# The last stage by single tiles instead of pairs: attention of one tile between its neighbours' output part and front

## The chip, the core and the metric

The kernel runs on one core of a Trainium2 chip. The metric is the time of the slowest (here the only) core in microseconds of device time. Engines: TensorE (PE; its weight loads are PEld), VectorE (DVE), ScalarE (ACT), GpSimd (POOL) and SyncE (SP, which issues DMAs). Each engine takes its instructions strictly in the order of its own program and waits at semaphores for the others.

## What is computed

Two layers on x of 8 batches x 256 tokens x 256 channels. The change touches the second layer alone, the last stage of the program:

```
x = x + expert_ffn(pooled)                          # x2 (shared part) + two routed rows a token, gathered by GpSimd
y = layernorm(x + relu(x Wd + bd) Wu + bu) * g + b  # adapter, weights chosen by batch
q, k, v = bitlinear(y)       # rms norm, times g, rounded to integers of 127 / row maximum, ternary weights
att = softmax(causal(q k^T / 4)) v                  # 16 heads of 16 channels
x = x + bitlinear(att)                              # output projection, again by row integers
x = x + fp8(x W_cat[id] + b_cat) W_f8^T + bias      # category product, fp8 rounding, fp8 product
```

## The kernel before, in words

A tile is two batches, 512 tokens; there are 4 tiles. A `Stream` holds the buffers and four of the eight PSUM banks for one tile; there are two streams. The stages ahead of the last one (conditioning, scan, pooling, routing, experts) are not touched.

The last stage is a loop `Fori(0, PAIRS)` of two turns on TensorE, VectorE and ScalarE. A turn treats two tiles, u = 0 and 1, side by side: `picked` (DVE: the routed rows weighted and summed), `adapter`, `attention` (quantization and projection of Q, K, V, then the attention steps, then the output projection) and `last_ffn` (category product, fp8 rounding, fp8 product, last sum). The order on each engine is the order in which the functions write it down; nothing is rescheduled.

The attention of a tile has NM = 12 steps, six a batch: two narrow ones (128 x 128 scores, 8 heads) and four wide ones (256 keys, 4 heads). A step m is:

- TensorE `logits` (L2134 causal mask, L2141 scores) into banks 0 and 1;
- VectorE `maxima` (L1656), in a narrow step also `less_maxima` (L1666);
- ScalarE `probs_out`: exponentials, one of 1,024 columns in a narrow step (L966), four of 256 in a wide one (L972);
- TensorE `transposed` (L2153), four 128 x 128 blocks for each of two banks, into bank 2 of a stream;
- a copy of each to SBUF: the even bank on VectorE (L1675), the odd one on ScalarE (L980);
- TensorE `weighted` (L2171), probabilities times V; after the last step of a query block a copy (L984), `heads_rows` (L2192) and `quotients` (L1682, L1684).

The loop over m takes both streams in turn: after `probs_ready` of (m, u) come the logits of m + 1, the transposes of m, and the weighted sum of the half-step before, which is the other stream's. While one tile's scores go through VectorE and ScalarE, TensorE works for the other.

Everything outside the attention steps is done in lockstep too, each small operation for u = 0 and then for u = 1. Lines: routed sum L1538, L1540, turned L2063, x L1544; adapter L1774, L2079, L2083, L916, L920, statistics L1173, root L924; quantization L929, L930 (squares and root), L1571, L1574, L1599, L942; integers turned L2097, copied L949; row scale spread L2113 and copied L954; output integers copied L1002; category product L1774 and bias L1721, fp8 rounding L1144 to L1148, fp8 copy L1009, last sum L1734. L1774 is the helper `add_up` and stands for many products.

A square root and an exponential need different function tables of ScalarE; the compiler puts an `ACT_TABLE_LOAD` where the function needed is not in the table loaded. VectorE and ScalarE wait at each own result that the next instruction reads (`step`, with `wait=False` in the paired helpers, where the other stream's operation goes between).

SyncE fetches x2, adapter and category weights for the next turn and stores the outputs; GpSimd gathers the routed rows.

## Time and profile before

| | us |
|---|---|
| median of 3 runs | 1290.62 (1283.96 to 1292.0) |
| profiled execution | 1290.51 |
| its span, first to last instruction | 1288.6 |
| last stage (871.8 to 1288.6) | 416.8 |

Busy over the whole span: TensorE 1012.8 us (79%), VectorE 773.7 (60%), ScalarE 499.0 (39%), GpSimd 68.9 (5%). Mean granted TensorE clock 0.878 of full speed. Such a share is an average over stages with different limits, so a stage is read by itself: a table of windows shows what each engine did in a stretch and what clock it had, a timeline shows the instructions of all engines in order of start, with the idle time ahead of each in brackets and the instruction that ended it.

### The profile page before, as it was taken

How to read it: one execution, taken by the hardware profiler on the slowest of the kernel's cores; microseconds unless marked ns; L12 is line 12 of the kernel's file. 1: busy time of each engine (PE TensorE's matmuls, PEld its weight loads, DVE VectorE, ACT ScalarE, POOL GpSimd, SP SyncE). 2: the span in 40 equal slices, each digit the busy share in tenths (PEclk: the TensorE clock that was granted, in tenths of full speed). 3: DMA queues.
4: the chain of work that ended last, by engine and by line, in shares of the span. 5: the costliest groups of instructions: out<-in, count | busy, mean ns of one | idle time of the engine just before them, and what ended most of it. 6: DMA issues, size and time to landing. Idle time of an engine off the chain costs nothing.

```text
span 1288.6 us, 16483 instructions
## 1 busy us (share of the span) xinstructions
PE 1012.8 (79%) x5282; PEld 603.3 (47%) x5283; DVE 773.7 (60%) x1484; ACT 499.0 (39%) x849; POOL 68.9 (5%) x77
## 2 busy tenths in 40 slices
PE   3996784879985859899899999994389954369964
PEld 1683232365942314644466666644157633236742
DVE  5665998453639994253232222226967776877876
ACT  1314685133036872311122222213437732356761
POOL 0000000000000000035000000045000000000000
PEclk9998787889987878899899999997679975678987
DMA  6000000124050002026111111155200002000000
GB/s 249 1 1 1 1 1 1 65 84 145 20 226 0 1 1 82 17 93 266 58 45 45 45 45 45 45 149 183 72 1 2 2 1 68 0 1 1 2 1 33
DMA packets 38410, 67.55 MB, mean 52 GB/s; under 512 B 8610, under 2 KB 28995, under 8 KB 36803
## 3 DMA queue, kind: packets, MB, share of 16 engines
q1 hardware_dynamic: 28930, 45.27, 10.6%
q0 software_dynamic: 3792, 16.26, 3.4%
q10 hardware_dynamic: 5616, 5.11, 1.2%
q8 instruction: 39, 0.64, 0.2%
q14 instruction: 33, 0.26, 0.1%
HBM read 44.73 MB, written 21.89 MB: 52 GB/s over the span
## 4 chain that ended last, share of the span: by engine, by line
PE 60%; DVE 26%; issue 7%; ACT 5%; SPq 2%; DVEq 0%; DMA 0%; ACTq 0%
PE psum L1774 38%; PE psum L1827 4%; PE psum L2141 3%; PE psum L2153 3%; DVE expert_w L1237 3%; DVE arena L1237 2%; PE psum L2014 2%; SPq L546 1%; PE psum L2171 1%; PE psum L2037 1%; PE psum L2134 1%; DVE arena L1323 1%; ACT expert_w L972 1%; DVE expert_w L1323 1%; PE psum L2022 1%
## 5 line engine op out<-in xcount | busy, mean ns | idle before, releaser
L1774 PE MATMUL psum<-expert_w,arena 128*128 x624 | 216.4, 490 | 4.2 <-DVE arena L1525 2.3
L1774 PEld LDWEIGHTS psum<-expert_w,arena 128*128 128x128 f32 x624 | 113.0, 191 | 51.9 <-issue 43.9
L1516 DVE SCALAR_TENSOR_TENSOR arena<-arena,psum 128x512 f32<-128x512 f32 x39 | 26.8, 687 | 129.1 <-ACT arena L895 129.1
L2097 PE MATMUL psum<-ident_b,arena 128*128 128x128 bf16 x64 | 7.4, 287 | 79.9 <-DVE arena L1041 61.8
L1774 PE MATMUL psum<-arena,w_in 128*128 128x512 f32 (+1 forms) x72 | 50.1, 841 | 15.2 <-DVE arena L1311 15.2
L905 ACT ACTIVATE arena<-psum 128x256 f32<-128x256 f32 x39 | 15.0, 384 | 118.8 <-PE psum L1774 118.8
L895 ACT ACTIVATE arena<-psum 128x512 f32<-128x512 f32 x39 | 23.3, 598 | 68.9 <-PE psum L1774 68.9
L1774 PE MATMUL psum<-arena,expert_w 128*128 128x512 f32 (+1 forms) x112 | 42.8, 542 | 7.0 <-DVE arena L1713 3.9
L1237 DVE SCALAR_TENSOR_TENSOR arena<-zpad_a,vecs,arena 128x512 f32<-128x512 f32 (+1 forms) x54 | 37.1, 746 | 17.3 <-ACT zpad_a L805 17.3
L1520 DVE SCALAR_TENSOR_TENSOR arena<-arena,psum 128x512 f32<-128x512 f32 x39 | 26.8, 688 | 32.3 <-PE psum L1774 32.3
L2097 PEld LDWEIGHTS psum<-ident_b,arena 128*128 128x128 bf16 x64 | 5.6, 129 | 83.0 <-DVE arena L1041 63.1
L1237 DVE SCALAR_TENSOR_TENSOR expert_w<-zpad_b,vecs,expert_w 128x512 f32<-128x512 f32 (+1 forms) x54 | 36.9, 748 | 9.3 <-ACT zpad_b L805 9.3
L1774 PE MATMUL psum<-expert_w 128*128 128x256 f32 (+1 forms) x144 | 39.6, 427 | 1.4 <-ACT expert_w L879 1.4
L1656 DVE TENSOR_REDUCE small_a<-psum 128x4 f32<-128x1024 f32 (+1 forms) x24 | 29.4, 1225 | 18.0 <-PE psum L2141 17.0
L1656 DVE TENSOR_REDUCE small_b<-psum 128x4 f32<-128x1024 f32 (+1 forms) x24 | 29.4, 1225 | 16.6 <-PE psum L2141 15.5
L1774 PEld LDWEIGHTS psum<-arena,w_in 128*128 128x128 f32 (+1 forms) x72 | 16.1, 244 | 45.3 <-issue 23.1
L1774 PE MATMUL psum<-expert_w,w_in 128*128 128x512 f32 (+1 forms) x72 | 37.2, 649 | 0.0
L1774 PEld LDWEIGHTS psum<-arena,expert_w 128*128 128x128 f32 x112 | 23.1, 210 | 25.5 <-issue 23.6
L1495 DVE SCALAR_TENSOR_TENSOR arena<-arena,psum 128x512 f32<-128x512 f32 x16 | 11.0, 688 | 37.6 <-ACT arena L889 37.6
L889 ACT ACTIVATE arena<-psum 128x512 f32<-128x512 f32 x16 | 9.6, 597 | 60.7 <-PE psum L1774 60.7
L1774 PEld LDWEIGHTS psum<-expert_w 128*128 128x128 f32 x144 | 27.2, 190 | 11.3 <-issue 8.4
L972 ACT ACTIVATE arena<-psum,small_a 128x256 f32<-128x256 f32 x64 | 30.4, 474 | 4.7 <-ACT arena L980 2.3
(555 smaller groups left out, 2221.3 us busy)
## 6 DMA issues: line engine op xcount, KB each, us to landing
expert_w<-in_expert_w POOLq DMA_DIRECT2D x5, 1536.0 KB, 13.2
expert_w<-in_expert_w SPq DMA_DIRECT2D x4, 1536.0 KB, 13.8
slot_in_scratch<-expert_w SPq DMA_DIRECT2D x1, 5120.0 KB, 18.6
arena<-slot_in_scratch SPq DMA_DIRECT2D x40, 128.0 KB, 2.0
slot_out_scratch<-arena ACTq DMA_DIRECT2D x39, 128.0 KB, 1.7
expert_w<-x_scratch SPq DMA_DIRECT2D x4, 512.0 KB, 5.5
expert_w<-in_cat_w SPq DMA_DIRECT2D x8, 256.0 KB, 3.4
x_scratch<-arena SPq DMA_DIRECT2D x3, 512.0 KB, 5.3
```

The lines of the kernel that those rows point to most:

```text
L895: a(slot_h[q], psum[:, q, :], ACT.Tanh, scale=0.5).then_inc(slot_tanh.sem, 1)
L972: step(t, a(s.probs[bank][:, cols], s.bank(bank)[:, cols], ACT.Exp, bias=s.sm(320 + g.at + bank * g.per + j, 1)), probs_ready if end else ...
L1237: return step(t, v.scalar_tensor_tensor(acc, s.zpad[0:p, which, :, j:j + S], col("conv_k", TAPS * chunk + j, p), acc, ALU.mult, ALU.add), ...
L1323: step(t, v.tensor_tensor_scan(total[:, tokens], one.broadcast_to([P, S]), part[:, tokens], 0.0, ALU.mult, ALU.add), sums_ready if end els ...
L1516: v.scalar_tensor_tensor(slot_h[q], slot_h[q], 1.0, psum[:, q, :], ALU.add, ALU.mult) \
L1520: v.scalar_tensor_tensor(slot_g[q], slot_h[q], 0.5, psum[:, 2 + q, :], ALU.mult, ALU.mult) \
L1656: step(t, v.tensor_reduce(out=s.sm(320 + g.at, 2 * g.per), in_=s.bank(0, 2).rearrange("p a (j k) -> p (a j) k", j=g.per), axis=AX.X, op=AL ...
L1774: ins = mm(dst, lhs, rhs, start=k == 0, stop=k == len(pairs) - 1)
L1827: ins = mm(s.bank(c)[:, k * P:(k + 1) * P], s.scaled[d % 2][:, k, c * P:(c + 1) * P], powers[:, d, :], start=d == 0 and k == 0, stop=d == ...
L2014: ins = mm(psum[:, bank, :], down_weight(m, c), g_buf[:, m, :], start=m == 0, stop=m == FC - 1, skip_group_check=True)
L2141: ins = mm(s.bank(bank)[:, j * g.width:(j + 1) * g.width], s.q_t[lanes, four, g.s * P:(g.s + 1) * P], s.k_t[lanes, four, g.b * S:g.b * S + ...
L2153: ins = nc.tensor.transpose(streams[bank].bank(2)[:, k * P:(k + 1) * P], s.probs[bank][:, k * P:(k + 1) * P], w["ident"][:, :])
```

## The change

The loop of the last stage is gone. The four tiles are written out, and the attention runs for one tile t at a time, `for t in range(TILES): for m in range(NM)`. Pieces of the neighbours' work stand in each step: of tile t + 1 the front (`picked_turned`, `narrow`, `wide`, adapter norm, quantization, Q, K, V) and of tile t - 1 the output part (`y_...`, `x3`, `cat`, `f8`). Which step takes which piece is written out by hand in `beside...` functions on each engine. Tile 0's front and tile 3's output part stand alone ahead of and behind the loop.

With it: both copies of transposes are on ScalarE now, and both banks are turned into bank 2 of the tile's own stream, one after the other, each waiting for the other's copy; probabilities have two sets of buffers (m % 2); V's scaling and the category bias move from VectorE to ScalarE; Q and K are projected in two halves through banks 0 and 1; the output part uses banks 2 and 3 and one set of buffers (`Tail`) for all tiles, in the room of the first expert's weights, the pads and `w_proj`; the squares of the two norms have counters of their own. Signals are counted by tile (`of(tile, k)`). `CHAIN` is only the count of ScalarE's and VectorE's own waits.

The core of the diff (the functions called in it are cut where they do what they did):

```diff
@@ SyncE
-            for t in range(1, PAIRS):
-                for u in (0, 1):
-                    sp.wait_ge(adapt_ready.sem, adapt_ready.at(t - 1, 1, u))
-                    adapter_in(t, u)
...
+            for i in range(2, TILES):
+                sp.wait_ge(adapt_ready.sem, adapt_ready.of(i - 2))
+                adapter_in(i // 2, i % 2)
+            for i in range(TILES):
+                if i + 2 < TILES:
+                    sp.wait_ge(f8_ready.sem, f8_ready.of(i))
+                    cat_weights_in((i + 2) // 2, i % 2)
+                sp.wait_ge(out_ready.sem, out_ready.of(i))
+                keep(out, i, Tail.out_t, out_stored[i % 2])
@@ ScalarE
+            def probs_t_out(t, m, bank):
+                s = streams[t % 2]
+                act.wait_ge(pe_probs_t[bank].sem, pe_probs_t[bank].of(t, m + 1))
+                if m:
+                    act.wait_ge(pe_heads.sem, pe_heads.of(t, m))
+                step(0, a(s.probs_tt[bank], s.bank(2), ACT.Copy), probs_t[bank])
+            def beside_early(t, m):
+                if 0 < t < TILES - 1:
+                    if m == 0:
+                        with_bias(t + 1)
+                    if m == 1:
+                        bottled(t + 1)
+                quantize(t, m if t else m + 3, (5, 6, 8, 11))
+                if t:
+                    if m == 11:
+                        half_out(t - 1)
+            def beside_late(t, m):
+                if 0 < t < TILES - 1 and m == 1:
+                    deviations(t + 1)
+                if t and m == 1:
+                    squares_out(t - 1)
+                quantize(t, m if t else m + 3, (3, 7, 12))
+                if t:
+                    if m == 7:
+                        y_out(t - 1)
+                    if m == 9:
+                        cat_out(t - 1)
...
+            # quantize, for i = t + 1: 3 squares, 5 integers_out 0, 6 scaled 1, 7 scaled 2, 8 integers_out 1, 11 integers_out 2, 12 values_out
+                for t in range(TILES):
+                    for m in range(NM):
+                        probs_out(t, m)
+                        before = (t, m - 1) if m else (t - 1, NM - 1)
+                        if m or t:
+                            probs_t_out(*before, 1)
+                        beside_early(t, m)
+                        probs_t_out(t, m, 0)
+                        if (m or t) and step_of(before[1]).last:
+                            heads_out(*before)
+                        beside_late(t, m)
+                        if t and m == NM - 1 and t + 1 < TILES:
+                            values_out(t + 1)
@@ VectorE
+            # beside(t, m), tile t + 1: 0 whole_x, 1 adapter_stats, 2 adapter_norm, 3 query_products, 4 query_integers,
+            #   5 key_products, 6 queries 0 and value_products, 7 queries 1 and rounded 1, 9 keys 0, 10 keys 1 and rounded 2
+            #   tile t - 1: 1 y_products, 3 y_integers, 5 y_diagonals, 8 x3_sum, 10 f8_values, 11 last_sum; tile t + 2: 11 picked_rows
+                for t in range(TILES):
+                    for m in range(NM):
+                        if m + 1 < NM:
+                            maxima(t, m + 1)
+                        beside(t, m)
+                        before = (t, m - 1) if m else (t - 1, NM - 1)
+                        if (m or t) and step_of(before[1]).last:
+                            quotients(*before)
+                        if m + 1 == NM and t + 1 < TILES:
+                            maxima(t + 1, 0)
@@ TensorE
+            # beside_early, tile t + 1: 0 picked_turned, 1 wide, 5 integers_t 0, 6 and 7 queries, 8 integers_t 1, 9 and 10 keys,
+            #   11 integers_t 2; tile t - 1: 11 f8_products
+            # beside_late, tile t + 1: 0 narrow, 11 values; tile t - 1: 6 y_turned, 7 y_projected, 9 cat_products
+                for t in range(TILES):
+                    for m in range(NM):
+                        pe.wait_ge(probs_ready.sem, probs_ready.of(t, m + 1))
+                        if m + 1 < NM:
+                            logits(t, m + 1)
+                        transposed(t, m, 0)
+                        before = (t, m - 1) if m else (t - 1, NM - 1)
+                        if m or t:
+                            weighted(*before)
+                        beside_early(t, m)
+                        transposed(t, m, 1)
+                        if (m or t) and step_of(before[1]).last:
+                            heads_rows(*before)
+                        beside_late(t, m)
+                        if m + 1 == NM and t + 1 < TILES:
+                            logits(t + 1, 0)
...
-            with pe.Fori(0, PAIRS) as t:
-                adapter(t)
-                attention(t)
-                last_ffn(t)
+            last_stage()
```

(The lines that begin with # sum up the tables of those functions. For tile 0 the steps are counted from 3, so that the front of tile 1 from its squares on lies beside tile 0.)

How the order moves, in three places. First TensorE in the middle of the attention, before: two half-steps, of the tile whose buffers are in the arena and of the one in the expert weights.

```order
L2134 MATMUL psum<-causal_a,ident_b 128x2x128 x2
L2141 MATMUL psum<-expert_w 128x256 x4
L2153 MATMUL psum<-ident,expert_w 128x128 x8
L2171 MATMUL psum<-arena 32x128 x8
L2200 REGISTER_ALU
L2134 MATMUL psum<-causal_a,ident_b 128x2x128 x2
L2141 MATMUL psum<-arena 128x256 x4
L2153 MATMUL psum<-ident,arena 128x128 x8
L2171 MATMUL psum<-expert_w 32x128 x8
```

Now TensorE in step 1 of tile 2: mask and logits (L2305, L2312), one bank's transposes (L2328), the weighted sum (L2346), the wide product of tile 3's adapter (L2243, L2246), the other bank's transposes, and the next step.

```order
L2305 MATMUL psum<-causal_a,ident_b 128x2x128 x2
L2312 MATMUL psum<-arena 128x256 x4
L2328 MATMUL psum<-ident,arena 128x128 x4
L2346 MATMUL psum<-arena 32x128 x8
L2243 MATMUL psum<-ident,expert_w 128x128 x8
L2246 MATMUL psum<-expert_w 128x256 x4
L2328 MATMUL psum<-ident,arena 128x128 x4
L2305 MATMUL psum<-causal_a,ident_b 128x2x128 x2
L2312 MATMUL psum<-arena 128x256 x4
```

The other tile's half-step between two steps of a tile is gone, and a neighbour's product stands there. Second, ScalarE in steps 0 and 1 of tile 1 (whose attention buffers are in expert_w; those of tiles 0 and 2 are in the arena): exponential L1019, copies of transposes L1034, bias L937, heads L1039, bottleneck L944, deviations L950, squares and root L955, L956, exponentials L1025.

```order
L937 ACTIVATE arena<-expert_w 128x256 x4
L1034 ACTIVATE expert_w<-psum 128x512
L1039 ACTIVATE expert_w<-psum 128x512
L1019 ACTIVATE expert_w<-expert_w 128x1024
L1034 ACTIVATE expert_w<-psum 128x512
L944 ACTIVATE arena<-psum,expert_w 128x256 x2
L1034 ACTIVATE expert_w<-psum 128x512
L950 ACT_TABLE_LOAD
L950 ACTIVATE small_a<-small_a,vecs 128x4
L955 ACTIVATE expert_w,small_a<-arena 128x256 x4
L956 ACTIVATE small_a<-small_a,vecs 128x4
L1025 ACT_TABLE_LOAD
```

The square roots and squares of tiles 2 and 0 stand between two exponentials of tile 1, with a table load on either side. Third, TensorE at the end of tile 2 (step 11 and the first logits of tile 3): transposes, weighted sum, integers turned (L2253), fp8 product, transposes, V's product (both L1933), logits.

```order
L2328 MATMUL psum<-ident,arena 128x128 x8
L2346 MATMUL psum<-arena 32x128 x8
L2253 MATMUL psum<-ident_b,expert_w 128x128 x8
L1933 MATMUL psum<-expert_w,f_w 128x512 x4
L2328 MATMUL psum<-ident,arena 128x128 x4
L1933 MATMUL psum<-tern_vo,expert_w 128x256 x8
L2305 MATMUL psum<-causal_a,ident_b 128x512 x2
L2312 MATMUL psum<-expert_w 128x128 x8
```

The logits of the next tile stand behind V's product, and this behind the fp8 product of the preceding one. Over the stage, the order of before has 8 table loads (four places in a loop of two turns), that of the change 15.

## Rows read from the trace of the kernel before

**Rows 1.** Windows: three parts of the loop's second turn; columns as headed.
```profile
core 0: us, PE busy (x) PEld busy (x) DVE busy (x) ACT busy (x) POOL busy (x), PEclk, DMA share, GB/s
1079.90:1163.30 83.40, 42.65 (x221) 27.51 (x222) 64.39 (x135) 34.25 (x62) 0.00 (x0) 0.70 0.00 1
1163.30:1238.70 75.40, 74.08 (x829) 52.01 (x829) 55.69 (x65) 54.52 (x100) 0.00 (x0) 0.96 0.01 2
1238.70:1288.60 49.90, 21.60 (x116) 12.80 (x116) 33.90 (x61) 13.60 (x29) 0.00 (x0) 0.70 0.05 22
```

**Rows 2.** Timeline, TensorE, a wide half-step: start, duration (us), line, operation, tiles.
```profile
1022.17 0.39 PE L2134 MATMUL psum<-causal_a,ident_b 128*128 128x256 bf16 x2
1022.49 1.13 PE L2141 MATMUL psum<-arena 32*128 32x256 f32 x8
1023.56 1.09 PE L2153 MATMUL psum<-ident,arena 128*128 128x128 f32 x8
1024.58 0.65 PE L2171 MATMUL psum<-expert_w 128*32 128x128 f32 x16
1025.16 0.39 PE L2134 MATMUL psum<-causal_a,ident_b 128*128 128x256 bf16 x2
```

**Rows 3.** Timeline, VectorE and ScalarE in the same stretch.
```profile
1023.67 1.22 DVE L1656 TENSOR_REDUCE small_a<-psum 128x4 f32<-128x1024 f32 x1 [1.03 <-PE psum L2141]
1024.73 0.60 ACT L980 ACTIVATE arena<-psum 128x512 f32<-128x512 f32 x1 [0.22 <-PE psum L2153]
1025.50 1.99 ACT L972 ACTIVATE arena<-psum,small_a 128x256 f32<-128x256 f32 x4 [0.17 <-ACT arena L980]
```

**Rows 4.** Timeline, a narrow half-step, all engines.
```profile
999.08 0.61 PE L2134 MATMUL psum<-causal_a,ident_b 128*128 128x512 bf16 x2
999.36 1.22 DVE L1666 TENSOR_TENSOR arena<-psum,small_a 128x1024 f32<-128x1024 f32 x1
999.62 1.16 PE L2141 MATMUL psum<-expert_w 32*128 32x128 f32 x16
1000.67 1.06 ACT L966 ACTIVATE arena<-arena 128x1024 f32<-128x1024 f32 x1 [0.17 <-DVE arena L1666]
1000.71 1.09 PE L2153 MATMUL psum<-ident,expert_w 128*128 128x128 f32 x8
```

**Rows 5.** Timeline, ScalarE: last square, table load and root of the output norm.
```profile
1244.51 0.42 ACT L929 ACTIVATE arena<-arena 128x256 f32<-128x256 f32 x1
1245.03 1.28 ACT L930 ACT_TABLE_LOAD   x1
1246.33 0.30 ACT L930 ACTIVATE small_a<-small_a,vecs 128x4 f32<-128x4 f32 x1
```

**Rows 6.** Timeline, routed rows and adapter, all engines.
```profile
882.57 1.40 PE L2063 MATMUL psum<-ident,w_in 128*128 128x128 f32 x8
884.06 1.22 DVE L1544 TENSOR_TENSOR expert_w<-expert_w,psum 128x1024 f32<-128x1024 f32 x1 [2.22 <-issue]
885.31 2.13 ACT L916 ACTIVATE expert_w<-expert_w 128x256 f32<-128x256 f32 x4 [1.52 <-DVE expert_w L1544]
887.52 1.43 DVE L1173 BATCH_NORM_STATS2 small_a<-psum 128x6 f32<-128x256 f32 x4 [2.24 <-PE psum L2083]
889.04 1.95 PE L2079 MATMUL psum<-ident,expert_w 128*128 128x128 f32 x16
890.83 1.89 PE L2083 MATMUL psum<-expert_w 128*128 128x256 f32 x8
```

**Rows 7.** Timeline, quantization and output part, all engines.
```profile
924.47 2.50 ACT L942 ACTIVATE expert_w<-expert_w,vecs,small_b 128x256 f32<-128x256 f32 x4
1254.46 1.02 ACT L1002 ACTIVATE arena<-psum 128x1024 bf16<-128x1024 bf16 x1 [5.35 <-PE psum L2097]
1263.16 3.72 PE L1774 MATMUL psum<-arena,expert_w 128*128 128x256 f32 x16 [1.95 <-DVE arena L1713]
1268.68 0.69 DVE L1144 TENSOR_SCALAR arena<-arena 128x1024 f32<-128x1024 f32 x1
1272.12 1.22 DVE L1148 TENSOR_TENSOR arena<-arena 128x1024 bf16<-128x1024 f32 x1
```

**Rows 8.** Timeline, TensorE at the start of the attention, at the low clock.
```profile
958.15 1.97 PE L2153 MATMUL psum<-ident,arena 128*128 128x128 f32 x8
```

More of the change, by code:

```diff
@@ new lines, in bottled, with deviations @@
+            def bottled(i):
+                s = streams[i % 2]
+                act.wait_ge(pe_bottle.sem, pe_bottle.of(i))
+                for b in range(BT):
+                    step(0, a(s.bottle[:, b * S:(b + 1) * S], s.bank(0)[:, b * S:(b + 1) * S], ACT.Relu,
+                              bias=s.adapt_bd[:, b:b + 1]), bottle_ready if b else None)
+            def deviations(i):
+                s = streams[i % 2]
+                act.wait_ge(adapt_stats.sem, adapt_stats.of(i))
+                step(0, a(s.sm(0, NS), s.stat_var, ACT.Sqrt, bias=col("eps5")), adapt_std)
@@ new lines, in mean_square, with squares @@
+            def mean_square(s, rows, scratch, at, done):
+                for k in range(NS):
+                    step(0, a(scratch[:, k, :], rows[:, k, :], ACT.Square, accum_out=s.sm(at + k, 1)))
+                step(0, a(s.sm(at + 4, NS), s.sm(at, NS), ACT.Sqrt, bias=col("eps6"), scale=1.0 / D), done)
+            def squares(i):
+                s = streams[i % 2]
+                act.wait_ge(adapt_ready.sem, adapt_ready.of(i))
+                mean_square(s, s.attn_in, s.adapt_y, 200, rms_in)
@@ new lines, in scaled, with integers_out @@
+            def scaled(i, g):
+                s = streams[i % 2]
+                act.wait_ge(quant_asked.sem, quant_asked.of(i, g))
+                for k in range(NS):
+                    row = s.quant[g][:, k, :]
+                    step(0, a(row, row, ACT.Identity, bias=col("magic"), scale=s.sm((212, 220)[g - 1] + k, 1)),
+                         quant_scaled if k == NS - 1 else None)
+            def integers_out(i, g):
+                s = streams[i % 2]
+                act.wait_ge(pe_int_t.sem, pe_int_t.of(i, g + 1))
+                step(0, a(s.int_tt, s.int_bank(0), ACT.Copy), int_t)
+                if g < 2:
+                    act.wait_ge(pe_scale.sem, pe_scale.of(i, g + 1))
+                    step(0, a(s.qk_scale_b, s.bank(1), ACT.Copy), scale_ready)
@@ new lines, in values_out, with squares_out @@
+            def values_out(i):
+                s = streams[i % 2]
+                act.wait_ge(pe_v.sem, pe_v.of(i))
+                for k in range(NS):
+                    step(0, a(s.v_rows[:, k, :, 0:HD], s.token_banks(0)[:, k, :].rearrange("p (h d) -> p h d", h=NH),
+                              ACT.Identity, bias=col("zero"), scale=s.sm(232 + k, 1)), v_ready if k == NS - 1 else None)
+            def squares_out(i):
+                s = streams[i % 2]
+                act.wait_ge(heads_ready.sem, heads_ready.of(i, 2 * BT))
+                mean_square(s, s.head_out, Tail.squares, 240, y_rms_in)
@@ L1760, in _ @@
             chain = dve_chain_3
-            with dve.Fori(0, PAIRS) as t:
-                picked(t)
-                adapter(t)
-                attention(t)
-                last_ffn(t)
+            last_stage()
         @block.tensor
@@ new lines, in weighted @@
+            def weighted(t, m):
+                s, g = streams[t % 2], step_of(m)
+                for bank in (0, 1):
+                    pe.wait_ge(probs_t[bank].sem, probs_t[bank].of(t, m + 1))
+                if g.first and g.s:
+                    pe.wait_ge(heads_ready.sem, heads_ready.of(t, g.s))
+                blocks = g.width // P
+                for kc in range(blocks):
+                    for bank in (0, 1):
+                        for j in range(g.per):
+                            four, place = g.heads(bank)[j]
+                            head = 4 * four + place
+                            at = (j * blocks + kc) * P
+                            ins = mm(s.bank(3)[32 * four:32 * four + 32, place * P:(place + 1) * P],
+                                     s.v_flat[:, (2 * g.b + kc) * NH * VW + head * VW:][:, 0:32],
+                                     s.probs_tt[bank][:, at:at + P], start=kc == 0, stop=kc == blocks - 1,
+                                     skip_group_check=True)
+                ins.then_inc(pe_heads.sem, 1)
```

1022 lines of the change are left out of this document (550 added, 472 removed).

## Prediction

> **What bounds the last stage now.** I read the stage table first [rows 1]. One loop turn, two tiles in lockstep, has three parts: a front of 83.4 us (routed rows, adapter, norm, quantization, Q, K, V), the attention of 75.4 us, and an output part of 49.9 us of which about 4.3 are the store. The turn before it has the same lengths within 0.5 us, so the stage takes 416.8 of the span's 1288.6 us. TensorE is busy 74.1 of 75.4 us in the attention, at clock 0.96; in the other two parts every engine idles a lot and the clock is 0.70. So the attention is bound by TensorE, the rest by latency, with VectorE the busiest (64.4 and 33.9 us).
>
> Then the timeline. A wide half-step on TensorE [rows 2] goes from 1022.17 to 1025.16: logits of the next step 1.39 us, eight transposes 1.02, the weighted sum 0.58; 2.99 in all. Two tiles alternate, so one tile's step has 6.0 us in which its own maxima (1.23), exponentials (four by 0.50, 2.0) and copy (0.60) [rows 3] hide behind the other tile.
>
> **The change, step by step.** It keeps nearly all of the arithmetic and reorders it: the attention runs for one tile alone, 4 by 12 steps, and a neighbour's front or output is put between. Busy sums of the new stage, from the same durations: about 247 us for TensorE, 276 for VectorE, 270 for ScalarE. None would forbid a stage well under 416.8. What sets the time is that one tile's steps form a ring through three queues that are each served in order.
>
> *The bare ring.* Into a wide step: logits 1.39, one bank's transposes 0.51, weighted sum 0.58 on TensorE, then ScalarE's copy 0.60 (it may not overwrite its buffer before that sum), then the exponentials 2.0: 5.1, and with three hand-overs of about 0.1, 5.4 us. The maxima (1.23) run beside this. Into a narrow step [rows 4]: logits 1.63, maximum 1.23, subtraction 1.22, exponential 1.06 and four hand-overs: 5.6. Eight and four of them: 65.6 us per tile, where a tile of the pair now pays 75.4 / 2 = 37.7. So 4 x 27.9 = 112 us are given away, for the chance to hide what lies outside the attention: 2 x (83.4 + 49.9) = 267 us. In this ring ScalarE has about 1.7 us free in each wide step, behind the exponentials; anything longer, or anything placed behind its copy, is on the path.
>
> *What is put into the ring of tiles 1 and 2*, over 5.4 or 5.6 [rows 5, 6, 7]:
> - Step 0, +4.6. ScalarE's bias (four by 0.51, 2.13) waits for VectorE's sum (1.22), this for the eight turns of the routed rows behind logits, transposes and weighted sum: 1.63 + 0.51 + 0.58 + 1.3 + 1.22 + 2.13 + two copies 1.20 + exponential 1.06 and hand-overs = 10.2.
> - Step 1, +10.6. The narrow product (1.9) is still ahead of the logits on TensorE: 1.4 late. Then 1.39 + 0.51 + 0.58, the wide product (1.95 + 1.89), statistics (1.43 and 0.46), square root 0.30, the squares of the preceding tile (four by 0.52, and root: 2.5), a table load 1.28, exponentials 2.0, hand-overs: 16.0. ScalarE has the deviations behind its copy and ahead of the next exponentials, so the whole adapter lies in the ring.
> - Step 3, +5.4: squares and root 2.5, two table loads 2.56.
> - Step 5, +1.5: turned integers 1.02 and scale 0.60 (partly in the free 1.7). Step 8, +3.0: the same beside a wide step, and the heads' copy. Step 2, +0.6: quotients.
> - Step 7, +6.3: 2.5 (scaling of V's integers), 1.02 and 0.60 (output integers and scale) stand between copy and exponentials, and VectorE comes 2 us late to the quotients after V's products and maxima (3.2).
> - Step 9, +6.3: the category product 3.72 and its bias copy 2.0, one after the other.
> - Step 11, +12.0. VectorE still rounds (0.7), then the five fp8 operations (three by 0.69, two by 1.22: 4.6), fp8 product 0.95, its copy 1.02, the copy of transposes 0.60, transposes 0.51, V's product 0.95, V's copy 2.0, first logits 1.63, maximum and subtraction 2.45, exponential 1.06, and eight hand-overs: 17.6. All of it is serial, since ScalarE's and TensorE's next step stands behind the fp8 copy and V.
> Sum +50.3: 115.9 us for each of the two. Tile 0 has only a front beside it: +20 (3.6, 3.0, 2.5, 1.5, 2.4, 3.7, 3.1, small ones), 85.7. Tile 3 has only an output, and eleven steps to its last exponentials: 74.8.
>
> *Ends.* The front of tile 0 alone: 83.4 less tile 1's quantization on VectorE (products and maxima 3 x 2.45, scales, integers, diagonals, four evacuations of 1.25; about 22), plus about 4 of latency that nothing covers now: 65.6. The output of tile 3 alone: one column of operations in place of two, with squares, products, integers 2.8, turning, 3.72, 2.0, 4.6 and so on: 37.1 plus the store of 4.3.
>
> Together 65.6 + 85.7 + 115.9 + 115.9 + 74.8 + 37.1 = 495.
>
> *How good is this bookkeeping?* Followed in the same way, the kernel before gives 80.0, 72.6 and 43.3 where the trace has 83.4, 75.4 and 45.6: 4.3% too little. 495 x 1.043 = 516. The clock comes on top. TensorE will be busy in some half of the stage, as in the two parts where [rows 1] shows 42.7 of 83.4 and 21.6 of 49.9 us and clock 0.70, and not as in the attention. Eight transposes take 1.97 at 1.2 GHz [rows 8] against 1.09 at 2.4. Were every one of TensorE's operations here 10% longer, the sum would grow by 16, 40% by 75; the ends were already at the low clock and lie within the 4.3%, so I take 10. With the store: 516 + 10 + 4.3 = 530, against 416.8: +113.
>
> *Table loads.* ScalarE loads a table 8 times in the stage now and 15 times then, since square roots lie between exponentials. A load takes 1.28 us and the next activation starts at 1246.33, 0.02 after its end [rows 5]; the sum has that: all loads together are 14 us of the 495. The Trainium skill (ScalarE: Activation LUTs, What ACT_TABLE_LOAD costs) puts a switch at about 2.66 us, the load and a drain of 1.38 behind it; by that the sum would be some 16 us higher. The trace has no such drain, so the row decides.
>
> **Costed at nothing:** tile 2's and 3's loads and gathers, issued when tiles 0 and 1 are past their adapters, some 80 us ahead; the output store, 4.3 us against more than 10 until its buffer is written again (step 11 to step 1). Were the store late, VectorE would stand in step 1, behind the maxima, up to the same few us. The loop's turn-round is gone, at most 3.7 us, inside the rounding.
>
> **Rivals.**
> 1. *The additions find room* (faster). The engines' sums allow it. With the ring alone the stage would be 65.6 + 4 x 65.6 + 37.1 = 365, x 1.043 and the store: 385, 32 less than now, 1258. For it: the neighbour's work on ScalarE, about 32 us per middle tile, against 20 us of free time in twelve steps. Against: much of it is placed behind the copy, and the waits for TensorE and VectorE stand in ScalarE's queue. It decides at 32 us of additions over all tiles; I count 129. 8%.
> 2. *Half of the additions.* Some of my waits overlap: -65, 1338. 8%, with a further 4% for within 1%, which needs three quarters of them gone.
> 3. *The clock.* If TensorE spends the tiles mostly at 1.2 GHz, with 40% on its operations: +75 instead of +10, 1468. The engine pauses 4 to 8 us in steps 1, 3 and 11. The Trainium skill (TensorE: Matmul & The Clock Gate, HAM oscillation — how this bites in real kernels) has such pauses between bursts throw the clock back again and again; by that rule this rival would be the case. The trace shows 0.70 in just such stretches, at a share of low-clock work that my 4.3% held. 10%.
>
> **Numbers.** The profiled execution took 1290.51 us and the median of the three runs is 1290.62, so the sum needs no shift: 1290.5 + 113, about 1402. The forecast has 70%; its own range is 1365 to 1440. The range for 8 in 10 runs into rivals 2 and 3: 1335 to 1450. Slower by over 1% (what a measurement of this kernel can tell from none): 70 + 8 + 10 = 88%; within 1% 4%; faster 8%.
>
> **What would show it.** In the new trace the distance between the exponentials of one tile is 5.4 to 5.6 where nothing is beside; near 16 in step 1 and 17 in step 11 of tiles 1 and 2, those tiles near 120 each and alike, tile 0 near 90; ScalarE idle ahead of bias, deviations and category copy, with TensorE or VectorE as releaser; 15 table loads; stage clock 0.75 to 0.85. Steps of 6 to 7 us throughout would make it wrong.

## The result and the profile after

The changed kernel takes 1486.14 us (median of four runs, 1484.46 to 1488.46) against 1290.03 (four runs, 1283.96 to 1292.0): ratio 1.153, 95% interval 1.149 to 1.157. The forecast was 1402 with a range of 1335 to 1450: the sign was right, the size was not. The span is 1482.7 us, of which the last stage has 614.9 where it had 416.8. All of the loss is there. (The stage begins at 867.8 us in this trace and at 871.8 in that of the kernel before, and between 867.7 and 873.0 in the traces of the experiments, though nothing ahead of it was changed. So a few us of a difference between two single times can lie ahead of the stage, and where it matters the stage is given by itself.)

The windows of the changed kernel, cut at the end of each tile's first exponentials: the front of tile 0, tiles 0 to 3, and the output part of tile 3. Columns as in [rows 1].

```profile
core 0: us, PE busy (x) PEld busy (x) DVE busy (x) ACT busy (x) POOL busy (x), PEclk, DMA share, GB/s
867.80:943.20 75.40, 37.47 (x149) 22.86 (x150) 43.98 (x92) 23.81 (x43) 18.40 (x18) 0.60 0.35 103
943.20:1052.00 108.80, 73.71 (x483) 45.47 (x488) 44.67 (x69) 51.09 (x91) 0.00 (x0) 0.63 0.00 1
1052.00:1196.80 144.80, 92.79 (x576) 58.79 (x582) 67.61 (x111) 65.05 (x118) 0.00 (x0) 0.64 0.03 8
1196.80:1340.20 143.40, 91.60 (x576) 58.56 (x582) 64.62 (x102) 65.01 (x117) 0.00 (x0) 0.67 0.03 8
1340.20:1435.10 94.90, 68.80 (x442) 43.88 (x444) 32.00 (x43) 42.30 (x80) 0.00 (x0) 0.63 0.00 1
1435.10:1482.70 47.60, 18.59 (x80) 10.14 (x82) 17.98 (x28) 11.55 (x22) 0.00 (x0) 0.61 0.05 22
```

Every part is longer than counted, and the clock is 0.60 to 0.67 in all of them, where the two-tile attention had 0.96 [rows 1]. TensorE's busy time in the stage, counted as 247 us, is 383. Next, a step of tile 3 that has nothing on its path beside it: the timeline of TensorE and ScalarE.

```profile
1371.32 1.99 ACT L1025 ACTIVATE expert_w<-psum,small_b 128x256 f32<-128x256 f32 x4
1373.37 0.61 PE L2305 MATMUL psum<-causal_a,ident_b 128*128 128x256 bf16 x2 [0.91 <-ACT expert_w L1025]
1373.91 2.08 PE L2312 MATMUL psum<-expert_w 32*128 32x256 f32 x8
1375.92 1.11 PE L2328 MATMUL psum<-ident,expert_w 128*128 128x128 f32 x4
1376.96 1.08 PE L2346 MATMUL psum<-expert_w 128*32 128x128 f32 x16
1378.19 0.60 ACT L1034 ACTIVATE expert_w<-psum 128x512 f32<-128x512 f32 x1 [4.25 <-PE psum L2346]
1378.82 1.99 ACT L1025 ACTIVATE expert_w<-psum,small_b 128x256 f32<-128x256 f32 x4
1378.84 1.11 PE L2328 MATMUL psum<-ident,expert_w 128*128 128x128 f32 x4 [0.80 <-ACT expert_w L1034]
```

The ring is the counted one: exponentials, then logits, one bank's transposes and weighted sum on TensorE, then ScalarE's copy, then exponentials. It takes 7.5 us (1371.32 to 1378.82) instead of 5.4. TensorE's part of it runs from 1373.37 to 1378.04, 4.67 us, where the forecast has 2.48; the exponentials (1.99 for four) and the copy (0.60) are unchanged. The same operations that take 0.39, 1.13 and 0.65 us in [rows 2] take 0.61, 2.08 and 1.08. That is the lower of TensorE's two clock levels, and the window says it too (the last number but two is the granted clock):

```profile
1363.00:1387.00 24.00, 18.47 (x114) 11.70 (x116) 8.76 (x15) 10.28 (x21) 0.00 (x0) 0.50 0.00 1
```

TensorE is at 1.2 GHz there although the records have it busy for 18.47 of 24 us; it pauses for 0.80 us behind ScalarE's copy and 0.91 behind the exponentials of a wide step (1.31 of a narrow one).

The longest step, 11 of tile 1 with the first logits of tile 2, 21.8 us (17.6 counted), by TensorE and the last operations on the other engines:

```profile
1180.95 1.89 PE L1933 MATMUL psum<-expert_w,f_w 128*128 128x512 bf16 x4 [3.39 <-DVE expert_w L1254]
1182.94 1.02 ACT L1010 ACTIVATE expert_w<-psum 128x1024 f16<-128x1024 f32 x1 [4.25 <-PE psum L1933]
1184.64 1.12 PE L2328 MATMUL psum<-ident,expert_w 128*128 128x128 f32 x4 [1.80 <-ACT expert_w L1034]
1185.55 1.92 PE L1933 MATMUL psum<-tern_vo,arena 128*128 128x256 bf16 x8
1187.56 2.35 ACT L983 ACTIVATE arena<-psum,vecs,small_a 128x256 f32<-128x256 f32 x4 [2.98 <-PE psum L1933]
1190.94 2.08 PE L2312 MATMUL psum<-arena 32*128 32x128 f32 x16
1194.40 1.22 DVE L1758 TENSOR_TENSOR arena<-psum,small_a 128x1024 f32<-128x1024 f32 x1
```

The serial chain of the forecast is there link by link, with the fp8 product at 1.89 us and V's at 1.92 where 0.95 each were counted. Step by step, for the middle tile (us between the ends of two exponentials, forecast and tile 1):

```
step             0     1    2    3    4    5     6    7    8     9    10   11    sum
forecast       10.2  16.0  6.0 10.8  5.4  7.1   5.6 11.7  8.4  11.7  5.4  17.6  115.9
changed kernel 12.9  18.6  8.1 12.5  7.5  9.8   7.4 12.5 11.5  14.6  7.5  21.8  144.8
```

No step stands out; each is longer by 0.8 to 4.2 us, the bare ones (4, 10) by 2.1.

### The profile page after: what moved, and what is told of

Same layout as the page of the kernel before. It is cut to its first block and busy times, and to the rows that moved or that the text cites. A ratio compares the mean times of both kernels' runs of the same rounds, so it can differ in the third digit from the quotient of the medians.

```text
span 1482.7 us, 15921 instructions
## 1 busy us (share of the span) xinstructions
PE 1119.3 (75%) x5258; PEld 658.6 (44%) x5283; DVE 736.4 (50%) x1408; ACT 552.9 (37%) x936; POOL 69.7 (5%) x77
## 5 line engine op out<-in xcount | busy, mean ns | idle before, releaser
L1933 PE MATMUL psum<-expert_w,arena 128*128 x624 | 216.4, 490 | 4.1 <-DVE arena L1631 2.3
L1933 PEld LDWEIGHTS psum<-expert_w,arena 128*128 128x128 f32 x624 | 113.1, 191 | 51.8 <-issue 43.9
L2305 PE MATMUL psum<-causal_a,ident_b 128*128 128x256 bf16 (+1 forms) x86 | 28.8, 420 | 108.1 <-ACT expert_w L1025 38.3
L2328 PE MATMUL psum<-ident,expert_w 128*128 128x128 f32 x192 | 45.7, 382 | 24.3 <-ACT expert_w L1034 24.3
L2328 PE MATMUL psum<-ident,arena 128*128 128x128 f32 x192 | 45.3, 380 | 23.2 <-ACT arena L1034 23.2
L2305 PEld LDWEIGHTS psum<-causal_a,ident_b 128*128 128x128 bf16 x96 | 6.9, 109 | 122.7 <-ACT expert_w L1025 43.1
L1933 PE MATMUL psum<-arena,w_in 128*128 128x512 f32 (+1 forms) x72 | 50.1, 842 | 12.9 <-DVE arena L1417 12.9
L1933 PE MATMUL psum<-expert_w 128*128 128x256 f32 (+1 forms) x168 | 54.2, 484 | 7.3 <-DVE expert_w L1651 3.3
L1034 ACT ACTIVATE expert_w<-psum 128x512 f32<-128x512 f32 x48 | 28.7, 597 | 74.6 <-PE psum L2346 69.1
L2328 PEld LDWEIGHTS psum<-ident,expert_w 128*128 128x128 f32 x192 | 30.1, 192 | 47.0 <-ACT expert_w L1034 31.6
L1034 ACT ACTIVATE arena<-psum 128x512 f32<-128x512 f32 x48 | 28.7, 597 | 59.7 <-PE psum L2346 53.9
L2328 PEld LDWEIGHTS psum<-ident,arena 128*128 128x128 f32 x192 | 30.0, 191 | 46.8 <-ACT arena L1034 31.0
L916 ACT ACTIVATE arena<-psum 128x512 f32<-128x512 f32 x39 | 23.3, 597 | 68.9 <-PE psum L1933 68.9
L1933 PEld LDWEIGHTS psum<-expert_w 128*128 128x128 f32 x168 | 37.7, 229 | 21.3 <-issue 8.4
L1343 DVE SCALAR_TENSOR_TENSOR arena<-zpad_a,vecs,arena 128x512 f32<-128x512 f32 (+1 forms) x54 | 37.1, 740 | 16.3 <-ACT zpad_a L826 16.3
L2312 PE MATMUL psum<-expert_w 32*128 32x128 f32 (+1 forms) x256 | 45.0, 509 | 0.0
L2312 PE MATMUL psum<-arena 32*128 32x128 f32 (+1 forms) x256 | 44.0, 500 | 0.0
## 6 DMA issues: line engine op xcount, KB each, us to landing
slot_in_scratch<-expert_w SPq DMA_DIRECT2D x1, 5120.0 KB, 18.7
```

Source lines behind the costliest of these rows:

```text
L916: a(slot_h[q], psum[:, q, :], ACT.Tanh, scale=0.5).then_inc(slot_tanh.sem, 1)
L1034: step(0, a(s.probs_tt[bank], s.bank(2), ACT.Copy), probs_t[bank])
L1343: return step(t, v.scalar_tensor_tensor(acc, s.zpad[0:p, which, :, j:j + S], col("conv_k", TAPS * chunk + j, p), acc, ALU.mult, ALU.add), ...
L1933: ins = mm(dst, lhs, rhs, start=k == 0, stop=k == len(pairs) - 1)
L2305: mm(s.bank(bank).rearrange("p (j k) -> p j k", j=g.per)[:, :, g.width - P:], ident_b[:, :], causal_a[:, 0:g.per * P].rearrange("p (j k) - ...
L2312: ins = mm(s.bank(bank)[:, j * g.width:(j + 1) * g.width], s.q_t[lanes, four, g.s * P:(g.s + 1) * P], s.k_t[lanes, four, g.b * S:g.b * S + ...
```

## Experiments

Theories. **Clock**: the ring and its additions are as counted, and what is missing is TensorE at 1.2 GHz on the ring's path, because the ring makes it pause in every step. **Additions** (the rival): the pieces beside the attention cost more than counted, by collisions in the in-order queues. They differ where the clock is raised with the order unchanged, and where the tiles run singly with nothing beside. Beside these runs the kernel before took 1289.2 to 1290.3 us. Each time below is a single execution, except the last experiment's; four of the changed kernel lay within 4.0 us of one another, so a difference of a few us rests on the traces and not on the time.

**Idle products in the ring.** Products of 512 columns whose result nobody reads, put where TensorE waits; they only add work.

```diff
+            def fill(t, m, n, late):
+                if t == 0 or m < 6 and (m or late):
+                    dst = streams[1 - t % 2].bank(2)
+                    for _ in range(n):
+                        mm(dst, ident_b[:, :], causal_a[:, 0:4 * P], start=True, stop=True, skip_group_check=True)
...
                         beside_late(t, m)
+                        fill(t, m, 4, True)
```

> The changed kernel with four idle products (bf16, 128x512, into a PSUM bank that nobody reads; in the later steps sixteen of 128 columns) on TensorE at the end of most attention steps, while it waits for the exponentials. Clock theory: the change lost 94 us more than my bookkeeping because one tile's ring leaves TensorE pauses, the clock stays at 1.2 GHz and a bare step takes 7.5 instead of 5.4 us. If the products are enough to bring the granted clock back, bare steps fall to 5.4 to 5.8 and the time to about 1400; if they are too few, the clock stays near 0.6, steps grow by up to 0.8 us and the time is 1490 to 1520. Rival (the ring is 7.5 us long for another reason: hand-overs, ScalarE, the written-out program): steps stay at 7.5 or grow whatever the clock does, 1490 or more.

Measured: 1456.97 us, 29 less than the changed kernel (the stage by itself 30.5). Between the two expectations: bare steps fall to 5.5 to 6.1 us in tile 3, but the mean clock of the whole is 0.85 only.

The same with six at the end of a step and two ahead of the second bank's transposes:

> As e1, with two idle products ahead of the second transposes and six at the end of a step, so that TensorE has almost no pause left at the low clock. Clock theory: granted clock of the tiles above 0.9, bare steps 5.4 to 5.8, the tiles 90, 120, 120, 78 us in place of 109, 145, 143, 95, time 1380 to 1410. Rival: bare steps 8 us or more, 1510 to 1550.

Measured: 1448.81 us, 37 less (the stage 40.3), short of the expectation. The windows of its four tiles have clock 0.87, 0.80, 0.79 and 0.82; steps 0, 1 and 11 of tile 1 are still 12.9, 20.2 and 20.4 us (12.9, 18.6 and 21.8 in the changed kernel, so step 1 has even grown). I put that down to TensorE standing for several us there (9.0 in step 1 of the changed kernel), which six products of 0.2 to 0.4 us do not fill; the next run tests it.

So a dose laid for each step of the middle tiles: 14 early in step 0, 24 late in step 1, 16 in step 3, and 38 over step 11 and the first logits of the next tile (steps 7 and 9 take narrow products into a part of a bank, steps 6 and 8 none):

```diff
+            def fill(t, m, late):
+                between = 0 < t < TILES - 1
+                n = ({1: 24, 3: 16, 9: 14}.get(m, 6) if between else 6) if late else (14 if between and m == 0 else 2)
+                if m == 11:
+                    idle(streams[t % 2].bank(0), 4 if late else 6)
+                elif t == 0 or m < 6 or m == 10:
+                    idle(streams[1 - t % 2].bank(2), n)
...
                 if t and m == 11:
+                    idle(streams[t % 2].bank(0), 10)
                     f8_products(t - 1)
...
                             logits(t + 1, 0)
+                            idle(streams[t % 2].bank(0), 14)
```

> e2 with idle products in the long pauses as well: in the middle tiles 14 in step 0, 24 in step 1, 16 in step 3, 14 in step 9, and 38 in five places of step 11 and behind the next tile's first logits. e2 left steps 1 and 11 at 20 to 21 us where the bookkeeping at the full clock has 16.0 and 17.6, and step 0 at 12.9 for 10.2. Clock theory: what e2 (1449) still lies above the bookkeeping is the clock of those steps; with it gone tiles 1 and 2 take 118 to 125 us each, 1405 to 1425. Rival (the additions were counted too low): steps 1 and 11 stay at 20 us or grow by what the products hold up, 1445 to 1480.

Measured: 1432.41 us, 54 less than the changed kernel, 7 outside the expectation. The stage by itself, from 873.0 to 1430.6, is 557.6 us, 57 less. Its windows for the same six parts:

```profile
873.00:948.50 75.50, 37.85 (x150) 22.81 (x150) 44.06 (x93) 23.82 (x43) 18.53 (x18) 0.60 0.35 103
948.50:1046.90 98.40, 85.64 (x604) 47.65 (x604) 44.67 (x69) 51.16 (x91) 0.00 (x0) 0.86 0.00 1
1046.90:1173.30 126.40, 103.92 (x796) 62.22 (x796) 67.59 (x111) 65.10 (x118) 0.00 (x0) 0.93 0.03 9
1173.30:1299.60 126.30, 103.86 (x796) 62.21 (x796) 64.61 (x102) 65.06 (x117) 0.00 (x0) 0.93 0.03 9
1299.60:1383.20 83.60, 68.76 (x545) 41.90 (x546) 31.95 (x43) 42.31 (x79) 0.00 (x0) 0.86 0.00 1
1383.20:1430.60 47.40, 22.03 (x110) 10.98 (x108) 18.00 (x28) 11.57 (x22) 0.00 (x0) 0.72 0.06 22
```

The middle tiles fall from 144.8 and 143.4 to 126.4 and 126.3 us (118 to 125 expected) at clock 0.93, with 220 more products each; the two ends, where no dose was laid ahead of the last step's, are as they were. And a bare step, in the timeline (L2395 are the idle products):

```profile
1329.26 0.39 PE L2305 MATMUL psum<-causal_a,ident_b 128*128 128x256 bf16 x2
1329.59 1.13 PE L2312 MATMUL psum<-expert_w 32*128 32x256 f32 x8
1330.65 0.66 PE L2328 MATMUL psum<-ident,expert_w 128*128 128x128 f32 x4
1331.23 0.65 PE L2346 MATMUL psum<-expert_w 128*32 128x128 f32 x16
1331.81 0.60 PE L2395 MATMUL psum<-causal_a,ident_b 128*128 128x512 bf16 x2
1332.03 0.60 ACT L1034 ACTIVATE expert_w<-psum 128x512 f32<-128x512 f32 x1 [2.19 <-PE psum L2346]
1332.66 1.99 ACT L1025 ACTIVATE expert_w<-psum,small_b 128x256 f32<-128x256 f32 x4
```

From the end of the exponentials ahead, 1329.21, to the end of these, 1334.65, it is 5.44 us: the counted 5.4. The window around it has the full clock:

```profile
1324.00:1346.00 22.00, 20.26 (x190) 11.77 (x189) 11.89 (x20) 11.40 (x20) 0.00 (x0) 1.00 0.00 1
```

The stage's own work, its order and its data are those of the changed kernel, with work added on TensorE and nothing taken away; what can make it faster is the clock. This shows the clock as cause of at least the 54 us. Not every step had its excess from it: step 1 of tile 1 falls only from 18.6 to 18.2 (16.0 counted), for its scores and transposes ran at the high clock in the changed kernel too (1.13 us at 1068.18 and 0.66 at 1069.25, the durations of [rows 2]).

**The attention by single tiles, alone.** The kernel before, with its loops turned round in the attention and nothing moved beside it.

```diff
-                for m in range(NM):
-                    for u, s in enumerate(streams):
+                for u, s in enumerate(streams):
+                    for m in range(NM):
                         pe.wait_ge(probs_ready.sem, probs_ready.at(t, m + 1, u))
```

(and in the same way on VectorE and ScalarE; the copies of transposes stay on the two engines).

> The kernel before with one thing of the change alone: inside a loop turn the attention of tile 0 runs through all twelve steps and then that of tile 1; nothing of the neighbours is put beside, buffers, copies and the loop stay. Bookkeeping at the full clock: step 5.0 (logits 1.39, both transposes 1.02 or maxima 1.23, exponentials 2.0, hand-overs), attention 2 x 60 = 120 in place of 75.4, time 1380. Clock theory: the ring is alone on TensorE, clock 0.5 to 0.6, step 6.7 to 7.0, attention about 160, time 1455 to 1470. Rival (the clock fell because of the neighbours' mixture): clock 0.9, 1380.

Measured: 1479.03 us, +189 over the kernel before, 9 over the expectation, and near the whole of the change's loss. The attention of the first pair:

```profile
950.80:1120.00 169.20, 128.12 (x850) 84.77 (x855) 57.43 (x67) 55.65 (x101) 0.00 (x0) 0.56 0.00 1
```

169.2 us instead of 75.4 [rows 1], at clock 0.56: 93.8 more for this pair and 93 for the other (168.6 us), 187 for two. TensorE is busy 128 us by the records with the same arithmetic that took it 74. The same kinds of products had 0.96 when two tiles alternated, so it is not their kind that lowers the clock but the way they are spaced. The rival theory falls here as the main cause: there are no pieces beside in this kernel, and the time is lost all the same.

With six idle products in each step:

```diff
+                        if not u and 0 < m < NM - 1 or u and m > 1:
+                            for _ in range(6):
+                                mm(streams[1 - u].bank(1), ident_b[:, :], causal_a[:, 0:4 * P], start=True, stop=True,
+                                   skip_group_check=True)
```

> e3 with six idle products (bf16, 128x512, into a bank of the other tile that is not in use) at the end of nearly every attention step. Clock theory: clock back above 0.9, step 5.0 to 5.3, attention about 125, 1385 to 1395, so 65 to 80 us less than e3 by adding work. Rival: six more products cost 2.6 us a step less what the pause hides, 1480 or more.

Measured: 1416.66 us, 62 less, some 22 over the expectation. The attention of the first pair:

```profile
951.40:1091.80 140.40, 116.80 (x957) 72.18 (x971) 57.43 (x67) 55.65 (x101) 0.00 (x0) 0.85 0.00 1
```

Its wide steps are 4.8 us where the clock is high and up to 6.7 where it isn't. The first and the last step of a pair's first tile and the first two of its second got no products. Narrow steps take 6.6 at the high clock too, where the expectation counted 5.0 for every step. What is left, 126 us, is the lost alternation at a mostly high clock; how much of it a clock of 1.00 throughout would still give back was not measured.

With two products instead of six, to see whether the clock comes back at once or in part:

> e3 with two idle products a step in place of e4's six (0.43 us at 2.4 GHz, 0.86 at 1.2). It asks how much of the pause has to be filled. If the clock follows the share of time that TensorE is busy smoothly: clock between e3 and e4, time half way, 1440 to 1455. If it stays low until there is nearly no pause left: steps of 6.7 to 7.0, 1470 to 1485.

Measured: 1447.3 us, half of the gain, as expected if the clock comes back in part.

```profile
954.40:1105.10 150.70, 119.29 (x894) 73.87 (x895) 57.42 (x67) 55.61 (x101) 0.00 (x0) 0.72 0.00 1
```

With no, two and six products a step the first pair's attention takes 169.2, 150.7 and 140.4 us at clock 0.56, 0.72 and 0.85. Of the 32 wide steps with two products, six take 4.8 us and twelve 6.65 to 6.66; the others lie between or have the heads' copy in them. The level changes from step to step, and the dose moves the share of time at the high one.

**Square roots left out.** All three roots of the stage become identities, so no table is loaded; this leaves the square roots out of the computation.

```diff
-                step(0, a(s.sm(0, NS), s.stat_var, ACT.Sqrt, bias=col("eps5")), adapt_std)
+                step(0, a(s.sm(0, NS), s.stat_var, ACT.Identity, bias=col("eps5")), adapt_std)
...
```

> The changed kernel with the square roots of the last stage left out (a scaled identity stands in their place, so adapter norm and row norms are wrong): no table switch is left in the stage but the first. Bookkeeping: 14 loads of 1.28 us, nearly all in the ring or in front and tail, 14 to 18 us less, 1468 to 1472. By a drain of 1.38 behind each load as well, 30 to 37 less, 1450 to 1456. Rival (loads lie in waits): within 4 us of 1486.

Measured: 1459.31 us, 27 less (the stage 30), more than the 14 to 18 expected. In the changed kernel the stage has 15 loads, which the table of lines gives as (busy sum and mean in ns, idle time ahead):

```profile
L956 ACT ACT_TABLE_LOAD x5 | 6.4, 1283 | 0.1
L1025 ACT ACT_TABLE_LOAD x5 | 6.4, 1283 | 0.1
L950 ACT ACT_TABLE_LOAD x3 | 3.8, 1283 | 16.2 <-DVE small_a L1284 11.2 <-DVE small_b L1284 5.0
L1019 ACT ACT_TABLE_LOAD x2 | 2.6, 1283 | 5.8 <-DVE arena L1758 5.8
```

That is 19.2 us in all; here there are none. The six steps that have two loads each (step 0 of tile 0, 1 and 3 of tiles 1 and 2, 1 of tile 3) fall by 2.5 to 2.9 us. A drain of the size of the load behind each would have made it 5; the activation behind the load shows none either (step 1, changed kernel):

```profile
1076.22 1.28 ACT L950 ACT_TABLE_LOAD   x1 [4.99 <-DVE small_a L1284]
1077.51 0.30 ACT L950 ACTIVATE small_a<-small_a,vecs 128x4 f32<-128x4 f32 x1
1080.32 1.28 ACT L1025 ACT_TABLE_LOAD   x1
1081.61 1.99 ACT L1025 ACTIVATE expert_w<-psum,small_b 128x256 f32<-128x256 f32 x4
```

The other 11 us of the stage come mostly from steps with no load in them (in tile 0, step 3 is 6.2 instead of 7.5, step 8 7.6 instead of 9.0, step 1 is as before). Those lengths lie between the ones at the two clock levels, so I put them down to the clock; that is argued and not shown.

**The fp8 part later.** In step 11 the fp8 product, its copy and the last sum go behind V and the next tile's first logits, out of the chain shown above.

```diff
                             logits(t + 1, 0)
+                        if t and m == 11:
+                            f8_products(t - 1)
```

(and in the same way on ScalarE and VectorE).

> The changed kernel with the fp8 product of the preceding tile, its copy and the last sum moved behind V and the next tile's first logits and maxima on all three engines. Bookkeeping: step 11 of tiles 1 and 2 (21.8 us now) loses the wait for the fp8 rounding, the product and the copy between the exponentials and V, some 6 to 7 us each, and gives 1 to 2 back in the next step: 1473 to 1478. If step 11 is long for another reason (the maxima stand behind the fp8 rounding on VectorE anyway): less than 4 us, 1482 to 1488.

Measured: 1477.84 us, 8 less, as expected; step 11 falls from 21.8 and 21.7 to 16.2 and 16.0, 11 us, and the stage by itself by 10.6, so next to nothing comes back in other steps. The same on top of the idle products, with 16 of them fewer about step 11 (22 in place of 38):

> e5 and e7 together: long pauses filled, and the fp8 part behind V and the next tile's first logits. The two act on different things (the clock; one addition), so the times should add: 1432 less 5 to 10, 1422 to 1428, step 11 of the middle tiles 18.7 to about 14. If the gain of e7 was the clock's: no less than 1430. Even then some 130 us above the kernel before, which is what the ring and its additions cost at the full clock.

Measured: 1433.97 us, no gain over 1432.41, where 1422 to 1428 was expected; it lies on the side that the expectation gives to the clock (no less than 1430). Step 11 is 17.5 and 15.8 instead of 18.7. But in tile 1 step 0 is 11.4 instead of 10.2 and steps 8 and 9 are 2.4 us longer together, and in tile 3 steps 1 and 9 are 12.8 and 16.2 instead of 10.5 and 14.5. No fp8 product was moved to step 0 of tile 1 (tile 0 has none beside it); ahead of it only the dose behind the first logits is smaller, 8 in place of 14. So this run changes two things at once, and whether the gain of the later fp8 part is lost to the smaller dose or to the new order stays open.

**Idle products in the kernel before**, in the parts outside its attention, where its clock is 0.70 [rows 1]: 26 in the front, 28 and 32 in the output part.

```diff
+                idle(streams[0].bank(3), 8)
+                pe.wait_ge(adapt_ready.sem, adapt_ready.at(t, 1, 1))
+                idle(streams[0].bank(3), 6)
+                pe.wait_ge(rms_in.sem, rms_in.at(t, 1, 1))
+                idle(streams[0].bank(3), 12)
                 for g in range(3):
...
                 for u, s in enumerate(streams):
+                    idle(s.bank(0), 14 if u == 0 else 18)
                     pe.wait_ge(f8_ready.sem, f8_ready.at(t, 1, u))
```

> The kernel before with idle products on TensorE while it waits for the first integers, for the output integers and for the fp8 values (26, 28 and 32 a loop turn, into banks nobody reads). The clock is 0.70 in these parts. Clock theory: turned integers, row scale, Q, output projection and fp8 product run at 2.4 GHz, about 1.5 us of the path in the front and 3 to 5 in the output part, a turn: 8 to 12 us less, 1278 to 1282. Rival (TensorE is not on the path there, or the products come in the way): 1288 to 1296.

Measured, ten executions: 1283.69 us (1282.17 to 1287.53) against 1289.73 (thirteen, 1283.75 to 1291.91), ratio 0.9961, interval 0.9944 to 0.9978. A gain of 0.4%, with an interval that leaves out no gain at all, but less than the 8 to 12 us expected; this kernel beats both. Its two turns:

```profile
867.80:1074.80 207.00, 156.30 (x1250) 99.74 (x1250) 154.07 (x260) 102.33 (x190) 17.56 (x18) 0.87 0.16 48
1074.80:1280.60 205.80, 153.36 (x1250) 98.41 (x1250) 153.91 (x260) 102.33 (x190) 0.00 (x0) 0.88 0.02 7
1026.60:1074.80 48.20, 32.78 (x176) 17.96 (x176) 33.89 (x61) 13.63 (x29) 0.00 (x0) 0.92 0.15 41
```

Clock 0.87 and 0.88 where the kernel before has 0.80 and 0.79 for its turns of 208.1 and 208.7 us. They give back 1.1 and 2.9 us, 4.0 for the stage; as much again of the difference between the two traces (8.0 us of span) lies ahead of the stage, where the kernels are alike. The output parts (the third line is the first of them) are 48.2 and 49.0 us at clock 0.92 and 0.91, instead of 49.4 and 49.9 at 0.70, so the higher clock is worth about 1 us there and not the 3 to 5 expected. The fronts gain 0 and 0.5, where 1.5 was expected of each, and the second attention, untouched, is 73.9 us instead of 75.4. By [rows 1] VectorE is busy 64.4 of the front's 83.4 us and TensorE 42.7, so its clock is worth little there.

## Why the prediction missed

- **What bounds the stage now, and that the change is slower**: right. The attention is the one part that TensorE fills, and the change takes its cover away.
- **The bare ring, 5.4 and 5.6 us**: right as a mechanism, and in size where the clock is high (5.44). At the clock that it got it is 7.5 and 7.0 to 7.1.
- **The additions, +50.3 in a middle tile**: 144.8 less twelve bare steps at the low clock (8 by 7.5, 4 by 7.1: 88.4) is 56; with the idle products 126.4 less 65.6 is 61, against 50.3 x 1.043 = 52. So the additions were counted up to some 4 to 8 us a tile too low. Steps 1, 8, 9 and 11 are 1.1 to 2.2 us above the count even then (18.2, 10.3, 13.2, 18.7 against 16.0, 8.4, 11.7, 17.6). One slip is seen: step 1 has two table loads, of which the sum took one; for the whole stage it has 14 us of loads, and they took 19.2. The rival theory of the experiments has this much of the truth.
- **Ends**: 75.4 and 47.6 against 68.4 and 43.0 (65.6 and 37.1 by 1.043, and the store): 12 us short. With one tile alone the clock fell to 0.60 and 0.61, below the 0.70 that the 4.3% held; how much of the 12 is the clock was not tested.
- **The clock, +10**: the step that failed. Stage 614.9 less 520 (495 by 1.043, and the store) is 95 where 10 stood: 12 in the ends, 83 in the four tiles (19.4, 24.0, 22.6, 16.9). Among the 47 steps between exponentials, 2.1 us for each of the 32 wide ones and 1.5 for each of the 15 narrow ones would be 90, an estimate from the bare steps that is enough for all 83 if nearly every step pays it; step 1 did not. The idle products took 57 off the four tiles. The remaining 37 were not brought back: 11.5 in the ends, 25.6 in the tiles, where the clock is 0.86 to 0.93, the idle products themselves stand in the queue and the additions were counted too low. How much of the 37 is clock was not separated. The stage's clock, expected at 0.75 to 0.85, was 0.63.
- **Why it was mis-sized.** The forecast took TensorE's mean busy share and asked which clock such a share had in the trace, then spread 10% over all of its work. Nor do its two sizes agree with one another: if 10% is 16 us, 40% is 64 and not 75. But it is the ring that decides: TensorE's operations are on its path in every step, without the other stream to hide them, and every bare step has pauses. Their 2.48 us became 4.67, 88% more, not 10. The rows had it, as [rows 8] shows the transposes at 1.97 for eight; that price belonged to all steps.
- **Rival 3**: the clock, at 10% and 1468 us, was the nearest; its 40% was too little as well, and it looked to the wrong pauses. It names those of 4 to 8 us in steps 1, 3 and 11, but the bare steps, whose pauses are under 1.4 us, ran at the low level throughout. The Trainium skill (TensorE: Matmul & The Clock Gate, A second HAM failure mode: psum-queue depth-cycling) tells of a kernel in which brief idle moments between groups of matmuls, often enough, let the clock go to and fro between its two levels. The trace agrees that brief pauses do it, with 0.80 and 0.91 us in a wide step; in the 24 us shown the clock did not go to and fro but stayed at 0.50, and in the serial kernels above it changes from step to step.
- **Rivals 1 and 2**: nothing for them. The neighbours' work that left the stretches alone is 266.6 - 75.4 - 47.6 = 144 us; the four tiles (491.9) took 154 more than the two attentions of single tiles with nothing beside (338.4). Measured by this kernel's own bare ring, which is longer (four times 88.4), it is 138. The pieces beside the attention cost about what they saved.
- **Costed at nothing**: tile 2's and 3's loads and gathers, and the store: right. From 944 us on the table of waits puts no idle time of TensorE, VectorE or ScalarE down to a transfer.
- **Table loads**: 15, right, 1.28 each with no drain. The Trainium skill (ScalarE: Activation LUTs, What ACT_TABLE_LOAD costs) puts 2.66 us on a switch; this trace, and the 2.5 to 2.9 us that two loads less were worth in the run without roots, do not agree.

What was to show it wrong, "steps of 6 to 7 us throughout", is what came, at 7.0 to 7.5 for the bare steps.

## What to carry to other kernels

Two streams in lockstep kept the busiest engine almost without a pause (74.1 of 75.4 us); taken apart, each stream's ring is paid in full, so write down one step of the ring, with TensorE's operations at the clock of a ring that pauses, before counting what else could be hidden. Here 48 steps of 7.0 to 7.5 us, bare, in place of 24 of 6.0 that served both tiles say more than all sums of busy time. And a piece put into an in-order queue inside a ring is hidden only as far as that engine waits just there.

## What was not expected of the hardware

- TensorE at the low clock (0.50) with 77% busy by the records (18.47 of 24.0 us) and pauses under 1 us in a step.
- In the serial kernel with two idle products a step, the granted clock was 1.00 from 968.0 to 974.5 us and 0.50 from 975.5 to 980.0, and TensorE's longest pause between 966 and that fall was 1.07 us.
- Idle products, pure work, made three kernels faster: by 54 us, 62 us and 0.4%. In tile 3 of the first of them, with two products of 0.60 us together behind the weighted sum and six of 1.46 behind the second transposes in a wide step, the granted clock was 1.00 (1324 to 1346 us).
- A third of the dose, two products a step instead of six, gave half of the gain (31.7 of 62.4 us).
